# A feed-forward stage in units of two tiles, with a fused four-bit rounding

**Trace summary.** The page is one execution under the profiler, slowest core; times in us unless marked ns, Lnnn a source line. Parts: engine busy times, 40 slices in busy tenths (PEclk is TensorE's granted clock), DMA queues, the critical chain, the costliest instruction groups (busy, mean ns, idle before and its releaser), DMA issues. The chain is left out here.

```text
span 1471.9 us, 22429 instructions
## 1 busy us (share of the span) xinstructions
PE 1289.4 (88%) x5818; PEld 769.6 (52%) x5818; DVE 977.7 (66%) x3054; ACT 738.8 (50%) x1913; POOL 305.9 (21%) x407
## 2 busy tenths in 40 slices
PE   4999998899999999999999699999867678866675
PEld 4666665454555555555554366666444445644453
DVE  4566665566666666666665366666599976669895
ACT  3444443366676666666667244444444434344442
POOL 1000001111121112112111000000166641126663
PEclk8999999799999999999999899999988989988887
DMA  8222221000000000000000122222000000000002
GB/s 228 72 80 80 78 81 36 1 1 1 1 1 1 2 2 0 1 0 1 1 1 1 44 73 86 79 72 88 23 1 1 1 0 1 1 1 0 1 0 57
DMA packets 32407, 44.11 MB, mean 30 GB/s; under 512 B 3944, under 2 KB 14384, under 8 KB 32304
## 3 DMA queue, kind: packets, MB, share of 16 engines
q1 hardware_dynamic: 32304, 42.97, 9.7%
HBM read 40.60 MB, written 2.36 MB: 29 GB/s over the span
## 5 line engine op out<-in xcount | busy, mean ns | idle before, releaser
L995 DVE CUSTOM_DVE_ANT_0 bank<-bank,mask_kq 128x512 f32<-128x512 f32 (+3 forms) x512 | 238.7, 519 | 189.9 <-PE bank L870 189.9
L1097 ACT ACTIVATE arena<-bank,nmax 128x512 f32<-128x512 f32 (+3 forms) x512 | 264.4, 525 | 158.2 <-DVE nmax L995 154.0
L646 ACT ACTIVATE hbuf<-tbuf 128x512 f32<-128x512 f32 x256 | 161.4, 633 | 251.3 <-DVE tbuf L544 247.7
L544 DVE SCALAR_TENSOR_TENSOR tbuf<-bank,wb 128x512 f32<-128x512 f32 x256 | 175.3, 691 | 160.0 <-PE bank L750 144.5
L757 PE MATMUL bank<-hbuf,downT 128*128 128x512 f32 x512 | 264.1, 599 | 11.5 <-ACT hbuf L646 11.5
L748 PE MATMUL bank<-yT_hi,upT_hi 128*128 128x512 f32 x256 | 184.9, 722 | 0.7 <-DVEq L321 0.7
L870 PE MATMUL bank<-q,k 64*128 64x512 f32 (+3 forms) x1024 | 175.0, 461 | 2.1 <-ACT arena L1097 1.2
L1154 POOL TENSOR_TENSOR vscaled<-arena,rinv 128x512 f32<-128x512 f32 x64 | 66.8, 1044 | 445.4 <-DVE rinv L1000 445.4
L879 PE MATMUL bank<-arena,vscaled 128*64 128x512 f32 (+3 forms) x1024 | 152.0, 439 | 0.0
L870 PEld LDWEIGHTS bank<-q,k 64*128 64x128 f32 x1024 | 89.1, 188 | 85.3 <-issue 37.4
L1390 PE MATMUL bank<-fdT,arena 128*128 128x128 f32 x384 | 70.7, 329 | 66.9 <-ACT arena L1329 66.7
(11 more groups left out here) (167 smaller groups left out, 2219.9 us busy)
## 6 DMA issues: line engine op xcount, KB each, us to landing
wb<-w_scratch SPq DMA_DIRECT2D x128, 256.0 KB, 3.1
out_dram<-x_res SPq DMA_DIRECT2D x1, 2048.0 KB, 8.7
arena<-in_L_attn_W_qkv_dram SPq DMA_DIRECT2D x3, 512.0 KB, 8.4
arena<-in_L_ffn_w_down_dram SPq DMA_DIRECT2D x1, 1024.0 KB, 7.1
arena<-in_L_attn_W_o_dram SPq DMA_DIRECT2D x1, 512.0 KB, 6.8
x_res<-in_L_attn_x_dram SPq DMA_DIRECT2D x1, 256.0 KB, 2.7
w_scratch<-wT SPq DMA_DIRECT2D x16, 16.0 KB, 1.4
arena<-in_L_ffn_w_down_dram SPq DMA_DIRECT2D x1, 176.0 KB, 3.3
```

The lines of the kernel that those rows point to most:

```text
L544: nc.vector.scalar_tensor_tensor(tbuf[g % 3][:, :], bank[g % 3][:, :], 0.0, wb[g // CPE % WBR][:, :], ALU.max, ALU.mult).then_inc(s["t"], 1)
L646: nc.scalar.activation(hbuf[g % 3][:, :], tbuf[g % 3][:, :], ACT.Square).then_inc(s["h"], 1)
L995: nc.vector.tensor_tensor_reduce(bank[c % 4][:, 0:w], bank[c % 4][:, 0:w], mask_kq[:, 0:w], -1.0, FAR, ALU.add, ALU.min, nmax[g % 2][:, m: ...
L1097: nc.scalar.activation(prob[g % 2][:, h, ROWS[kt]:ROWS[kt + 1]], bank[c % 4][:, 0:S - kt * P], ACT.Exp, scale=-1.0, bias=nmax[g % 2][:, m: ...
```

**Old kernel.**

| what | value |
|---|---|
| median of three runs | 1472.49 us (1468.18 to 1475.03) |
| profiled execution, time | 1473.64 us |
| profiled execution, span | 1471.9 us |
| DVE busy | 977.7 us (66%) |
| PE busy | 1289.4 us (88%) |
| ACT busy | 738.8 us (50%) |
| POOL busy | 305.9 us (21%) |
| first to last product of the feed-forward stages (L1186, 64 of them) | 1061.0 to 1451.6 us |

**Task.**

```python
x = x + 0.5 * moe(layernorm(x))        # 8 experts, 2 chosen
x = x + attention0(layernorm(x))       # 16 heads
x = x + 0.5 * moe(layernorm(x))
x = x + 0.5 * ffn(layernorm(x))
x = x + attention1(layernorm(x))       # one head
x = x + 0.5 * ffn(layernorm(x))

def fp4_quant_dequant(x):              # blocks of 16
    scale = max(max(abs(xb)) / 6, 1e-12)
    xn = xb / scale
    idx = searchsorted([0.25, 0.75, 1.25, 1.75, 2.5, 3.5, 5.0], abs(xn))
    return [0, 0.5, 1, 1.5, 2, 3, 4, 6][idx] * sign(xn) * scale

def ffn(x):                            # w_gate, w_up: 352 x 128, w_down: 128 x 352
    h = silu(fp4_linear(x, w_gate)) * fp4_linear(x, w_up)
    return fp4_linear(h, w_down)       # fp4_linear rounds both operands
```

**Modification.** A unit is now two tiles (UW = 2): silu, product, rounding, transposes, the copy and the addition each handle 704, 768 or 256 elements in one instruction. The eight PSUM banks become one tensor, so that one instruction reads two banks. Gate, up, transposes and down have one pair of banks (or one bank) instead of two copies; the transpose of the next batch's input shares a bank with the gate. The rounding has nine steps: the mask and the affine step are replaced by one |2^22 v| on ACT into a 16-bit tile with one copy, and DVE's addition and subtraction take the larger of that and the constant as they go. The normalised values have two buffers, and their statistics are computed half a batch earlier. The lines "..." stand for code with the same roles as before.

```diff
-        bank = [psum(f"bank{i}", [P, 512]) for i in range(8)]
+        banks = psum("bank", [P, 8, 512])
+        bank = [banks[:, i, :] for i in range(8)]
...
+        f_a = carve(UW * F // 2).bitcast(BF16)
+        yn_pair = [yn, sb("yn1", [P, TPB, D])]
...
+        def grid_steps(y, val, mag, q, mx, nsc, nud, inv):
...
+            return [
+                lambda: nc.vector.tensor_reduce(mx[:, 0:blocks], yb, AX, ALU.max, apply_absolute_value=True),
+                lambda: nc.vector.tensor_scalar(nsc[:, 0:blocks], mx[:, 0:blocks], -1.0 / 6.0, -1e-12, ALU.mult, ALU.min),
+                lambda: nc.vector.tensor_scalar(nud[:, 0:blocks], mx[:, 0:blocks], NUDGE / 6.0, NUDGE * 1e-12, ALU.mult, ALU.max),
+                lambda: nc.vector.reciprocal(inv[:, 0:blocks], nud[:, 0:blocks]),
+                lambda: nc.gpsimd.tensor_tensor(vb, yb, over(inv), ALU.mult),
+                lambda: nc.scalar.activation(mag, val, ACT.Abs, scale=2.0 ** 22),
+                lambda: nc.vector.scalar_tensor_tensor(val, mag, MAGIC, val, ALU.max, ALU.add),
+                lambda: nc.vector.scalar_tensor_tensor(val, mag, MAGIC, val, ALU.max, ALU.subtract),
+                lambda: nc.gpsimd.tensor_tensor(q_out, q_in, q_over, ALU.mult),
             ]
...
+            def body(T, first, last):          # VectorE
+                for u in range(JF + 3 if last else JF):
...
+                    if follows and t == 0:
+                        x_step(T, n, 0)
+                        x_step(T, n, 1)
+                        x_step(T, n, 2)
+                        x_step(T, n, 3)
+                    if follows and t == 1:
+                        x_step(T, n, 6)
+                    if u < JF:
+                        product(T, u, first, last)
+                    if follows and t == 1:
+                        x_step(T, n, 7)
+                    if u < JF:
+                        h_step(T, u, 1, first)
+                    if active(u - 1, JF, first, last):
+                        h_step(T, u - 1, 7, first)
+                    if u < JF:
+                        h_step(T, u, 2, first)
+                        h_step(T, u, 3, first)
+                        h_step(T, u, 4, first)
+                    if active(u - 1, JF, first, last):
+                        h_step(T, u - 1, 8, first)
+                    if active(u - 3, JF, first, last):
+                        add_out(T, u - 3)
+                    if not last and t == 0:
+                        ln_stats(dve, s, T, n + 1, F_LINKS)
...
+                for u in range(JF + 1 if last else JF):          # GpSimd
...
+                    if follows and t == 0:
+                        x_part(T, n, 4)
                     if follows and t == 1:
+                        x_part(T, n, 8)
+                    if u < JF:
+                        h_part(T, u, 5, first)
+                    if active(u - 1, JF, first, last):
+                        h_part(T, u - 1, 9, first)
+                    if not last and t == 0:
+                        ln_rstd(pool, s, T, n + 1, shifted=True)
...
+                for u in range(JF + 2 if last else JF):          # ScalarE
...
+                    if u < JF:
+                        silu(T, u, first)
+                    if active(u - 1, JF, first, last):
+                        magnitude_h(T, u - 1, first)
+                    if follows and t == 0:
+                        magnitude_x(T, n)
+                    if active(u - 2, JF, first, last):
+                        copy_h(T, u - 2, first)
+                    if not last and t == UPB - 1:
+                        ln_norm_scalar(act, s, T, n + 1)
+                    if follows and t == UPB - 1:
+                        copy_x(T, n)
...
+            def gate_up(T, u, first):          # TensorE
...
+                if u >= 1 or not first:
+                    pe.wait_ge(s["sg"], T.at(JF, u))
+                for w in range(UW):
+                    last = nc.tensor.matmul(bank[w][:, 0:F], xt[w], fgT[:, :], start=True, stop=True)
+                last.then_inc(s["g"], 1)
+                if u >= 1 or not first:
+                    pe.wait_ge(s[f"hc{(u - 1) % 2}"], chain_at(T, u - 1, 1))
+                for w in range(UW):
+                    last = nc.tensor.matmul(bank[2 + w][:, 0:F], xt[w], fuT[:, :], start=True, stop=True)
+                last.then_inc(s["u"], 1)
...
+                for u in range(JF + 3 if last else JF):
...
+                    if u < JF:
+                        gate_up(T, u, first)
+                    if active(u - 2, JF, first, last):
+                        transpose_h(T, u - 2)
+                    if follows and t == UPB - 1:
+                        transpose_x(T, n, T.at(JF, u + 1))
+                    if active(u - 3, JF, first, last):
+                        down(T, u - 3)
```

More of the change, by code:

```diff
@@ L99, in macaron_kernel @@
         at = 0
[L100 to L105, removed]
+        UW = 2
+        f_x, f_xv = carve(S), carve(S)
+        f_xa = carve(S // 2).bitcast(BF16)
+        at_attn1 = at
+        f_sg = [carve(UW * F) for _ in range(2)]
+        f_h = [carve(UW * F) for _ in range(2)]
+        f_v = [carve(UW * F) for _ in range(2)]
+        f_q = [carve(UW * FT * P).rearrange("p (w k) -> p w k", w=UW) for _ in range(2)]
         f_xT = [carve(S), sb("f_xT1", [P, S])[:, :]]
-        f_qT = [carve(FT * P).rearrange("p (c t) -> p c t", c=FT) for _ in range(2)]
+        f_qT = [carve(UW * FT * P).rearrange("p (w c t) -> p w c t", w=UW, c=FT) for _ in range(2)]
+        f_a = carve(UW * F // 2).bitcast(BF16)
+        at = at_attn1
         a_q = [carve(S) for _ in range(2)]
@@ L246, in quant_steps @@
                 lambda: pool.tensor_tensor(qb, vb, over(sc), ALU.mult),
+            ]
+        XSTEPS = 9
+        X_ACT = 5
+        NUDGE = 1.0 + 2.0 ** -21
+        def grid_steps(y, val, mag, q, mx, nsc, nud, inv):
+            width = 1
+            for n in y.shape[1:]:
+                width *= n
+            blocks = width // BLK
+            yb, vb = (t.rearrange("p (b k) -> p b k", k=BLK) for t in (y, val))
+            over = lambda t: t[:, 0:blocks].rearrange("p (b a) -> p b a", a=1).broadcast_to([P, blocks, BLK])
+            if len(q.shape) == 3:
+                w = q.shape[1]
+                q_out = q.rearrange("p w (b k) -> p w b k", k=BLK)
+                q_in = val.rearrange("p (w b k) -> p w b k", w=w, k=BLK)
+                q_over = nsc[:, 0:blocks].rearrange("p (w b a) -> p w b a", w=w, a=1).broadcast_to([P, w, blocks // w, BLK])
+            else:
+                q_out, q_in, q_over = q.rearrange("p (b k) -> p b k", k=BLK), vb, over(nsc)
+            return [
[8 more added lines that the diff above has]
+                lambda: nc.gpsimd.tensor_tensor(q_out, q_in, q_over, ALU.mult),
             ]
@@ L365, in ln_norm_scalar @@
             act.wait_ge(s["rstd"], T.of(1, n + 1))
-            act.wait_ge(s["yT"], T.of(1, n))
+            if n:
+                act.wait_ge(s["yT"], T.of(1, n - 1))
             for t in range(TPB):
-                nc.scalar.activation(yn[:, t, :], x[:, T.tile(n, t), :], ACT.Identity, scale=rstd[:, t:t + 1],
+                nc.scalar.activation(yn_pair[n % 2][:, t, :], x[:, T.tile(n, t), :], ACT.Identity, scale=rstd[:, t:t + 1],
                                      bias=shift[:, t:t + 1]).then_inc(s["yn"], 1)
@@ L559, in body @@
                         next_norm_vector(dve, name, s, T)
-                    if last and g in (CH + 8, CH + 10, CH + 12):
-                        next_quantise(dve, name, {CH + 8: (0, 1, 2, 3), CH + 10: (5,), CH + 12: (7, 8)}[g])
+                    if last and g in (CH + 8, CH + 12):
+                        next_quantise(dve, name, {CH + 8: (0, 1, 2, 3), CH + 12: (6, 7)}[g])
                     for n, o in ((1, 0), (2, CH)):
@@ L613, in body @@
                     next_rstd(pool, name, s, T)
-                    next_quantise(pool, name, (4, 9))
+                    next_quantise(pool, name, (4, 8))
                 else:
@@ L1174, in macaron_kernel, with chain_at, pair, units @@
         F_LINKS = TPB
[L1175 to L1192, removed]
+        UPB = TPB // UW
+        JF = 2 * UPB
+        CHAIN = 9
+        def chain_at(T, u, k):
+            return T.at(CHAIN * JF // 2, u // 2 * CHAIN + k)
+        def pair(i):
+            return banks[:, i:i + UW, 0:F]
+        def units(tile):
+            return tile.rearrange("p (w f) -> p w f", w=UW)
+        def h_steps(u):
+            b = u % 2
+            product = lambda: nc.vector.tensor_tensor(units(f_h[b]), pair(2), units(f_sg[b]), ALU.mult)
+            return [product] + grid_steps(f_h[b], f_v[b], f_a, f_q[b][:, :, 0:F], bmax[b], bscale[b], bnudged[b], binv[b])
+        def x_steps(n):
+            y = yn_pair[n % 2][:, :, :].rearrange("p t d -> p (t d)")
+            return grid_steps(y, f_xv, f_xa, f_x, xmax, xscale, xnudged, xinv)
         def ffn_vector(dve, name):
@@ L1198, in x_step @@
                 if k:
```

(175 more changed lines are left out.)

49 lines of the change are left out of this document (8 added, 41 removed), and 2 rows, old and new, of the table kinds.

**Predicted.** VectorE was taken to bound the feed-forward stages. Its work falls 5.8 us a batch, 2.6 come back; 3.2 over 16 batches is 51 us, less 3 for fill and drain: 48 us less, 1424 us, between 1402 and 1450.

**Effect.** Run time went down by 0.97%.

| | before | after |
|---|---|---|
| median | 1473.1 us (6 runs) | 1457.33 us (6 runs, 1455.53 to 1462.26) |
| profiled span | 1471.9 us | 1455.4 us |
| DVE busy | 977.7 us | 931.2 us |
| ACT busy, POOL busy | 738.8, 305.9 us | 723.3, 296.8 us |
| first product to last addition, first feed-forward stage | 147.0 us | 142.6 us |

The ratio is 0.9903, interval 0.9888 to 0.9918: 15.8 us of 1473 are gone, a third of what was forecast. In the profiled executions, whose spans differ by 16.5 us, the two feed-forward stages account for 4.4 and 10.4 us. Another 1.8 us lie ahead of the first product (1061.02 us before, 1059.24 us after); no run shows what they come from.

A forecast was written before the change was run, and what follows sets the result against it.

The forecast's parts named there:

- the fall of VectorE's work by 5.8 us a batch: Feed-forward stages: mask step removed, normalised input's share and merged instructions together cut VectorE's work by 5.8 us a batch.
- the 2.6 us a batch set aside for waits: Feed-forward stages: longer two-tile chain, single-copy banks at batch borders and scale steps behind GpSimd return 2.6 us a batch.
- VectorE sets the pace: Feed-forward stages: VectorE takes 4.29 us a tile, 17.1 us a batch of four; TensorE and ScalarE wait on it.
- The mask step goes, 3.6 us a batch: VectorE's masking step, 744 ns a tile, goes: 3.0 us a batch, and about 0.6 us more for the normalised input.
- Merging saves 0.14 us fixed for each of 16 instructions, 2.2 us a batch: VectorE in feed-forward: merging two tiles saves an estimated 0.14 us start-up each, 16 instructions a batch, 2.2 us.
- Fill and drain, 3 us: Start and end of the two feed-forward stages: longer fill and drain cost 3 us of the gain.
- The way to the other side: engines in turn, over 8.9 us a unit against 8.6: Single bank and rounding-tile copies make engines alternate: over 8.9 us a two-tile unit against 8.6, about 1483 us; slower: 0.05.

**Why the prediction was wrong.**

The direction was right, the size was not: 48 us forecast, 15.8 us measured, and 1457 us lies outside the range of 1402 to 1450.

The main cause of the outcome: fusing the rounding alone, in units of one tile and in the order of before, makes the kernel 33 us faster (1437.37 against 1470.56 us, ratio 0.977), and the rest of the change gives half of that back (ratio 0.990 for the whole). Two things that give it back were shown by repairing them in the changed kernel. With TensorE's down matmuls put ahead of the transposes of the next input, the ratio was 0.983, some 11 us better. With the magnitude of the next input in PSUM, so that VectorE's two rounding passes of that input no longer stand behind GpSimd's multiplies, it was 0.982, some 12 us better. With both it was 0.972, some 27 us better and level with the fused rounding alone.

The steps of the prediction that failed are the fall of VectorE's work by 5.8 us a batch, which was 2.4 us, and the 2.6 us a batch set aside for waits, which had no term for the order on TensorE.

How the rest of the cost splits is in part open. With units of one tile and all else of the change the ratio was 0.993. By the ratios merging two tiles is then worth 3.5 us, within the noise; by the feed-forward stages of one execution each it is 12 us. In that kernel TensorE's transposes also follow the gates by two tiles, in place of four in the change. Which of the order and the single copies costs how much was not tried by itself; as both repairs keep the single copies, these do not stand in the way of the gain.

Point by point:

- *VectorE sets the pace.* Right for the kernel before: VectorE was busy 16.4 to 16.8 us of a full batch of 18.3 to 18.5, and the fused rounding alone, which took 2.4 us of that, shortened the batch by 2.0 us. The 17.1 us of the forecast were too low, because 14 tiles in 60 us took in the shorter batches of the stage's end, which compute no further statistics and, at the last, round no next input. After the change it no longer holds: with the magnitude in PSUM VectorE was busy 0.9 us a batch less, and the middle batches stayed at 16.9 us.
- *The mask step goes, 3.6 us a batch.* Right as the source of the gain, with too large a size. The kernel with the fused rounding alone lost 2.4 us of VectorE's busy time a batch (16.6, the mean of two full batches before, to 14.2). The rounding passes that remain also read two SBUF tensors, and once a batch one of them still stands behind GpSimd (1.1 us for 352 elements, which take 0.46 us undisturbed).
- *Merging saves 0.14 us fixed for each of 16 instructions, 2.2 us a batch.* This term failed as a saving of VectorE's time. Its busy time a batch was 14.2 us with 46 one-tile instructions in the old order and 14.2 us with 30 two-tile ones after the change; only against one-tile units in the new order, with 15.4 us, did merging save 1.2 us. The fixed cost of an instruction was about right: the merged product takes 886 ns against 2 x 524, 0.16 us less. One likely reason for the rest is in the rows: durations of neighbouring instructions overlap. In one batch after the change they add up to 15.7 us within 14.16 us of busy time, in one before to 19.9 us within 16.8, so part of each start-up was hidden already. The other is that the two-tile multiplies of GpSimd last 1.4 to 1.9 us, and a pass that begins beside one waits for its end: the first rounding pass of 512 elements took 1.56 us where it takes 0.69 us with one input in PSUM.
- *2.6 us a batch come back through longer chains, batch borders and waits of the scale steps.* The batch fell from 18.4 to 16.95 us in the middle of the second stage, by 1.4 and not by 3.2. VectorE's busy time fell by 2.4 us in place of 5.8, and its idle time rose from 1.8 to 2.8. Of the waits that were named, the product's at the border stayed what it was (22.2 us in all before, 20.3 after), and the scale steps of the next input stood in few batches after the change (median 0.18 us, at most 1.31). What was not seen is the order on TensorE: the transposes of the next input waited 2.85 us for GpSimd, with the down matmuls of an older unit queued behind them and the next gate behind those. So VectorE's addition, which waits for the down matmuls, waited 35.4 us in all, against 7.3 us before. Not seen either was that the rounding passes would stand behind GpSimd as the mask had done.
- *Fill and drain, 3 us.* Mixed. From the first product of the last batch to the last addition the second stage took 21.4 us before and 19.7 after, the first stage 22.7 and 24.9; with the fused rounding alone 16.8 and 21.2. Against that kernel the change loses 3 to 4 us at the end of each stage.
- *The way to the other side: engines in turn, over 8.9 us a unit against 8.6.* It did not come: a two-tile unit takes 8.5 us in the middle of the second stage, against 9.2 us for two tiles before.

**What to carry to other kernels.**

Time a fusion and a re-blocking apart: here the fusion was worth 33 us and the rest of the change hid half of it. When units grow and buffers shrink to one copy, go through each engine's program order at the border between batches, and put work whose data is ready ahead of work that must wait, above all on the engine that everything else waits for. Do not add up mean durations of rows to price a merge: compare the busy time of a stretch, since neighbours overlap and waits for GpSimd sit inside the durations. And time repairs together as well as singly, since the time that one engine saves can turn into a wait for another.

**What the runs showed of the hardware.**

A VectorE rounding pass with both inputs in SBUF did not run beside a GpSimd multiply that reads SBUF. The first rounding pass of 512 elements took 1.56 us on average beside one, and in the border shown it ended 0.56 us after it; with one input in PSUM, 14 passes beside such multiplies took 0.66 to 0.69 us. The product, which reads PSUM and SBUF, never varied (877 to 893 ns in 32). The Trainium skill, SBUF — State Buffer, section "Who interferes with whom", says that a VectorE instruction with two SBUF inputs contends with a GpSimd instruction that reads SBUF; the trace agrees. A scale step of 32 elements with one SBUF input stood too: 1.31 us in place of 0.18.

The other direction was seen as well. GpSimd's first multiply of 704 elements took 1.90 us in the middle batches, begun some 0.16 us after the start of a VectorE rounding pass of 0.83 us. In the first unit of each of the two stages, where no such pass ran ahead of it, the same multiply took 1.38 and 1.39 us.

TensorE's clock fell at the border of the batches, in the kernel after (window, length, busy us of PE, PEld, DVE, ACT and POOL, granted clock):

```profile
1400.19:1403.50 3.31, 0.46 (x5) 0.23 (x4) 3.31 (x5) 1.84 (x4) 2.64 (x5) 0.60 0.00 0
1403.50:1407.20 3.70, 3.70 (x17) 3.70 (x18) 2.07 (x5) 1.22 (x3) 2.22 (x2) 0.50 0.00 0
```

In the 3.3 us before the transposes TensorE was busy 0.46 us; in the 3.7 us that followed the granted clock was 0.50, the lower of its two levels (1.2 GHz), and twelve down matmuls took 2.77 us. In the next unit, at a granted clock of 1.00 (2.4 GHz), they took 1.50 us. So a wait on TensorE here cost the wait and about 1.3 us more behind it.
